# Self attention in causal form over contiguous heads, and maxima spread into the query stack by VectorE in all attention layers

### Which function is being tuned?

```python
def _L1_attn_ref(inputs, qkv_kernel, qkv_bias):
    b, s, e = inputs.shape                      # 8, 256, 128
    hidden, heads = (E, H)                      # 128, 16
    qkv = jnp.einsum('bse,ef->bsf', inputs, qkv_kernel) + qkv_bias
    qkv_heads = qkv.reshape(b, heads, s, -1)    # row 16*t + j of head h is part j of token 16*h + t
    q, k, v = jnp.split(qkv_heads, 3, axis=-1)
    scale = 1.0 / np.sqrt(2.0 * hidden)
    qk = jnp.einsum('bhse,bhte->bhst', q, k) * scale
    mask = jnp.triu(jnp.full((s, s), -jnp.inf, dtype=jnp.float32), k=1)
    attn = jax.nn.softmax(qk + mask, axis=-1)
    out = jnp.einsum('bhst,bhte->bhse', attn, v).reshape(b, s, e)
    return out

x = x + _L0_attn_ref(_layernorm(x, axis=-1), ...)
x = x + _L0_xattn_ref(_layernorm(x, axis=-1), ctx_1024, ctx_1024, mask_1x1xSxS2_bk0, ...)
x = x + _L0_ffn_ref(_layernorm(x, axis=-1), ...)
x = x + _L1_attn_ref(_layernorm(x, axis=-1), ...)
x = x + _L1_xattn_ref(_layernorm(x, axis=-1), ctx_1024, ctx_1024, pos_S2, ...)
x = x + _L1_ffn_ref(_layernorm(x, axis=-1), ...)
```

### What was edited?

In self attention the causal tiling of the second cross attention is used. The DMAs bring the pairs of parts into a buffer of their own, and four VectorE copies a step put them into the stacks with each head contiguous, in an order in which the first 128 columns are the first 8 tokens of a head. The masks shrink to two 128 x 128 triangles. In all three attention layers the maxima are transposed by TensorE to 48 rows and copied by ScalarE, and VectorE then spreads these rows over all 16 heads of the query stack (rows 64 to 111), where selector rows in the key stack, written once per layer, pick the three rows of a head. The operands of the score matmuls are 64 rows for the maxima and 112 for the exponentials (96 and 128 before).

```diff
--- before
+++ after
...
-    i = np.arange(SEQ)
-    tok = (i % 16) * 16 + i // 16
+    tok = (p % 8) * 16 + p // 8
     hide = np.where(tok[None, :] > tok[:, None], HIDDEN_SCORE, 0)
-    put("head_mask_q", hide.reshape(2, 128, SEQ).transpose(1, 0, 2).reshape(128, -1))
-    put("head_mask_k", hide.T.reshape(2, 128, SEQ).transpose(1, 0, 2).reshape(128, -1))
+    put("own_tri_q", hide)
+    put("own_tri_k", hide.T)
...
     c0["mask_k"] = keep("mask_k", [128, 512], BF16)
     c1["tri_q"], c1["tri_k"] = tri("tri_q"), tri("tri_k")
-    own["mask_q"] = keep("head_mask_q", [128, 2, 512], BF16)
-    own["mask_k"] = keep("head_mask_k", [128, 512], BF16)
+    own["tri_q"], own["tri_k"] = tri("own_tri_q"), tri("own_tri_k")
...
-                for dst, src in ((c1["tri_q"], "tri_q"), (c1["tri_k"], "tri_k"), (seg_mask_b, "seg_mask")):
+                for dst, src in ((c1["tri_q"], "tri_q"), (c1["tri_k"], "tri_k"),
+                                 (own["tri_q"], "own_tri_q"), (own["tri_k"], "own_tri_k"), (seg_mask_b, "seg_mask")):
                     for i in range(4):
                         dve.tensor_copy(dst[:, i, :], mask_of[src])
-                for i in range(2):
-                    dve.tensor_copy(own["mask_q"][:].rearrange("p q (i k) -> p q i k", i=2)[:, :, i, :],
-                                    mask_of["head_mask_q"].rearrange("p (q k) -> p q k", q=2))
-                dve.tensor_copy(own["mask_k"][:], mask_of["head_mask_k"])
...
-    causal = layer == "cross1"
+    causal = layer != "cross0"
...
+    fill[ROWS + 2].append(("spread", 1, 0))
     EARLY_PAIRS = 1 if own_kv else 6
     fill[3].append(("stack", 2, 0))
     if own_kv:
         fill[ROWS] += [("v_flat", 2, 0), ("stack", 2, 1)]
+        fill[12].append(("permute", 2, 0))
...
-    USES = {"proj": 1, "rows": 0 if own_kv else 1, "norm": 1, "v_rows": 1, "oT": 1, "y": 0 if own_kv else 1}
+    USES = {"proj": 1, "rows": 1, "norm": 1, "v_rows": 1, "oT": 1, "y": 0 if own_kv else 1}
...
+            by_col = sb("by_col", [48, 2, 16, SEQ], BF16)
...
-            peak_rows = sb("peak_rows", [48, TURN, SEQ], BF16)
             oT = sb("oT", [128, TURN, SEQ])
+        peak_rows = sb("peak_rows", [48, TURN, SEQ], BF16)
+        picked = sb("picked", [48, HEADS])
+        pick = sb("pick", [48, HEADS, 16], BF16)
...
-        peak_in = [sem(f"peak_in{p}") for p in range(TURN)]
-        PEAK_DMAS = 16 * (6 if own_kv else 1)
+        peak_rows_ready, peaks_spread, picks_ready = sem("peak_rows_ready"), sem("peaks_spread"), sem("picks_ready")
+        permuted = sem("permuted")
...
-            if own_kv:
-                first = HEADS * lo + h
-                return stack[:, p, :, :].rearrange("p a n -> p (a n)")[:, first:first + HEADS * (n - 1) + 1:HEADS]
             return stack[:, p, h, lo:lo + n]
...
-                        if n == 0 and (s[0] is not None or s[1] >= TURN):
+                        if own_kv:
+                            if n == 0 and not_first(s):
+                                sp.wait_ge(permuted, after(s, 2, 0))
+                                sp.sem_inc(passed_sp, 1)
+                        elif n == 0 and (s[0] is not None or s[1] >= TURN):
...
-                            sp.dma_start(q_stack[8 * i:8 * i + 8, b, :, :], part[:, c, 0, :]).then_inc(stack_in[b], 16)
-                            sp.dma_start(k_stack[8 * i:8 * i + 8, b, :, :], part[:, d, 1, :]).then_inc(stack_in[b], 16)
+                            q_to = by_col[8 * i:8 * i + 8, 0, :, :] if own_kv else q_stack[8 * i:8 * i + 8, b, :, :]
+                            k_to = by_col[8 * i:8 * i + 8, 1, :, :] if own_kv else k_stack[8 * i:8 * i + 8, b, :, :]
+                            sp.dma_start(q_to, part[:, c, 0, :]).then_inc(stack_in[b], 16)
+                            sp.dma_start(k_to, part[:, d, 1, :]).then_inc(stack_in[b], 16)
...
-                    elif what == "parts" and own_kv:
-
-                        sp.wait_ge(peak_ready, after(s, 1, 1))
-                        for n in range(3):
-                            row = q_stack[96 + n:97 + n, b, :, :].rearrange("o a n -> o (a n)")
-                            for q in range(2):
-                                sp.dma_start(row[:, 128 * HEADS * q:128 * HEADS * (q + 1)], peak_part[:, b, q, n, :])\
-                                   .then_inc(peak_in[b], 16)
...
-                    if own_kv:
-                        out = out.rearrange("p (b r h) -> p b h r", b=2, h=HEADS)
-                        src = src.rearrange("p (b h r) -> p b h r", b=2, h=HEADS)
                     act.activation(out, src, ACT.Copy).then_inc(T_ready, 1)
...
-                            act.activation(vT[:], misc[:, 0:SEQ], ACT.Identity, bias=w["bias"][:, 2:3]).then_inc(v_ready, 1)
+                            act.activation(vT[:].rearrange("p (r f h) -> p h f r", f=2, h=HEADS),
+                                           misc[:, 0:SEQ].rearrange("p (h f r) -> p h f r", f=2, h=HEADS), ACT.Identity,
+                                           bias=w["bias"][:, 2:3]).then_inc(v_ready, 1)
...
-                    elif what == "rows" and not own_kv:
+                    elif what == "rows":
                         act.wait_ge(misc_full, m(1))
                         act.activation(peak_rows[:, b, :], misc_b[0:48, :], ACT.Copy).then_inc(misc_free, 1)
                         act.wait_ge(misc_free, m(2))
-                        act.dma_start(q_stack[96:99, b, :, :], peak_rows[:, b, :]).then_inc(peak_in[b], 16)
+                        act.sem_inc(peak_rows_ready, 1)
...
-                            act.activation(oT[:, b, :, :], misc[:, 0:SEQ].rearrange("p (j r) -> p j r", r=16), ACT.Copy)\
+                            act.activation(oT[:, b, :, :].rearrange("p j (f r) -> p f j r", f=2),
+                                           misc[:, 0:SEQ].rearrange("p (f j r) -> p f j r", f=2, j=16), ACT.Copy)\
                                .then_inc(misc_free, 1)
...
+                rows = ident[0:48, :].rearrange("k (n h) -> k h n", n=8)
+                link(dve.reduce_sum(picked[:], rows[:, :, 0:3], AX.X))
+                link(dve.tensor_scalar(pick[:], picked[:].unsqueeze(2).broadcast_to([48, HEADS, 16]), -1.0, None, ALU.mult))
+                for p in range(TURN):
+                    dve.tensor_copy(k_stack[64:112, p, :, :].rearrange("k h (t r) -> k h t r", r=16),
+                                    pick[:].unsqueeze(2).broadcast_to([48, HEADS, 16, 16])).then_inc(picks_ready, 1)
...
+                    elif what == "permute":
+                        if s[0] is not None or s[1] >= TURN:
+                            dve.wait_ge(probs_free, after((s[0], s[1] - TURN), NEXP, NEXP + RING))
+                        dve.wait_ge(stack_in[b], after_turn(s, STACK_DMAS, STACK_DMAS))
+                        for i, to in enumerate((q_stack, k_stack)):
+                            for f in range(2):
+                                ins = dve.tensor_copy(to[0:48, b, :, 128 * f:128 * f + 128].rearrange("p h (j r) -> p h j r", r=8),
+                                                      by_col[:, i, :, :].rearrange("p j (h f r) -> p f h j r", f=2, r=8)[:, f])
+                            ins.then_inc(permuted, 1)
...
+                    elif what == "spread":
+                        dve.wait_ge(peak_rows_ready, after(s, 1, 1))
+                        dve.tensor_copy(q_stack[64:112, b, :, :], peak_rows[:, b, :].unsqueeze(1).broadcast_to([48, HEADS, SEQ]))\
+                           .then_inc(peaks_spread, 1)
...
-                                first = HEADS * 128 * kh + h
-                                ins = nc.tensor.transpose(misc[:, c:c + 8], v_flat[:, first:first + HEADS * 127 + 1:HEADS], ident[0:8, 0:8])
+                                first = HEADS * kh + h
+                                ins = nc.tensor.transpose(misc[:, c:c + 8], v_flat[:, first:first + 32 * 127 + 1:32], ident[0:8, 0:8])
...
-                            pe.wait_ge(stack_in[b], after_turn(s, STACK_DMAS, STACK_DMAS))
+                            if own_kv:
+                                pe.wait_ge(permuted, after(s, 2, 2))
+                            else:
+                                pe.wait_ge(stack_in[b], after_turn(s, STACK_DMAS, STACK_DMAS))
...
-                            lhs = heads_of(q_stack, b, h0 + i, 128 * qh, 128)[0:96]
...
-                                ins = mm(heads[:, i, k0:k0 + wide], lhs, heads_of(k_stack, b, h0 + i, k0, wide)[0:96],
+                                ins = mm(heads[:, i, k0:k0 + wide], lhs, heads_of(k_stack, b, h0 + i, k0, wide)[0:64],
...
-                            pe.wait_ge(peak_in[b], after_turn(s, PEAK_DMAS, PEAK_DMAS))
+                            pe.wait_ge(peaks_spread, after(s, 1, 1))
+                            if not not_first(s):
+                                pe.wait_ge(picks_ready, TURN)
...
-                                    ins = mm(out[:, 256 * k2:256 * k2 + 256], heads_of(k_stack, b, h0 + i, 128 * k2, 128),
```

(15 more changed lines are left out.)

### What does the profiler show before the change?

How to read it: one execution, slowest core, us unless ns; L and a number is a source line. 1 busy time by engine, 2 the same in 40 slices (tenths; PEclk the granted TensorE clock), 3 DMA queues, 4 the chain that set the end, 5 groups by cost and what they waited for, 6 DMA issues and landing times. The chain is left out here.

```text
span 1887.1 us, 27059 instructions
## 1 busy us (share of the span) xinstructions
PE 1463.2 (78%) x9209; PEld 833.0 (44%) x9209; DVE 812.4 (43%) x2075; ACT 682.4 (36%) x1468; POOL 367.2 (19%) x451
## 2 busy tenths in 40 slices
PE   2699999638788747999757999999996367777465
PEld 1376776414344425666523334333332244454233
DVE  7476765324335256666522122222221243433565
ACT  1266666213333346777511221222212122323121
POOL 0477787111101032111210000000000110100100
PEclk9799999768989978999955566676667577877687
DMA  4200000031321130000012220222200223221000
GB/s 121 19 2 0 0 0 2 23 34 18 30 23 20 16 89 1 1 0 1 0 20 20 21 21 11 21 20 21 22 4 6 39 25 29 27 25 18 1 1 22
DMA packets 81036, 36.44 MB, mean 19 GB/s; under 512 B 30217, under 2 KB 77888, under 8 KB 80832
## 3 DMA queue, kind: packets, MB, share of 16 engines
q1 hardware_dynamic: 80144, 35.06, 14.9%
q10 hardware_dynamic: 816, 0.39, 0.2%
HBM read 12.83 MB, written 1.05 MB: 7 GB/s over the span
## 5 line engine op out<-in xcount | busy, mean ns | idle before, releaser
L1034 ACT ACTIVATE cross_probs<-cross_scores_exp 128x1024 f32<-128x1024 f32 (+1 forms) x128 | 117.3, 918 | 287.3 <-PE cross_scores_exp L1231 148.3
L1094 DVE TENSOR_REDUCE cross_peak<-cross_scores_max 128x2 f32<-128x512 f32 (+1 forms) x224 | 146.0, 685 | 142.9 <-PE cross_scores_max L1198 141.3
L1094 DVE TENSOR_REDUCE self_peak<-self_scores_max 128x2 f32<-128x512 f32 x128 | 88.5, 691 | 234.7 <-PE self_scores_max L1198 234.7
L1198 PE MATMUL self_scores_max<-k_stack,q_stack 96*128 96x256 bf16 x256 | 142.0, 644 | 0.0
L1220 PE MATMUL self_scores_exp<-q_stack,k_stack 128*128 128x256 bf16 x256 | 140.6, 639 | 0.0
L1034 ACT ACTIVATE self_probs<-self_scores_exp 128x1024 f32<-128x1024 f32 x64 | 65.6, 1025 | 199.3 <-PE self_scores_exp L1220 199.3
L1584 DVE TENSOR_TENSOR moe_h_low<-moe_h,moe_h_high 128x512 fp32r<-128x512 f32 x128 | 88.1, 689 | 75.7 <-ACT moe_h_high L1572 75.2
L516 POOL TENSOR_TENSOR seg_swapped<-seg_swapped,table 128x256 f32<-128x256 f32 x128 | 100.0, 781 | 66.5 <-DVE seg_swapped L622 66.5
L564 ACT ACTIVATE seg_probs<-seg_scores,seg_neg_peak 128x80 f32<-128x80 f32 x256 | 80.5, 327 | 81.5 <-DVE seg_neg_peak L625 81.5
L968 POOL TENSOR_TENSOR cross_full<-cross_term 128x256 f32<-128x256 f32 x32 | 23.2, 725 | 397.5 <-DVE cross_term L1089 397.5
L1569 ACT ACTIVATE moe_h<-moe_h,b 128x512 f32<-128x512 f32 x128 | 84.7, 662 | 38.2 <-PE moe_h L1616 33.1
(11 more groups left out here) (379 smaller groups left out, 3068.1 us busy)
## 6 DMA issues: line engine op xcount, KB each, us to landing
q_stack<-cross_part SPq DMA_DIRECT2D x96, 64.0 KB
k_stack<-cross_part SPq DMA_DIRECT2D x96, 64.0 KB
moe_raw<-in_L_ffn_W SPq DMA_DIRECT2D x16, 256.0 KB, 3.1
q_stack<-self_part SPq DMA_DIRECT2D x48, 64.0 KB
k_stack<-self_part SPq DMA_DIRECT2D x48, 64.0 KB
self_yT<-self_oT SPq DMA_DIRECT2D x128, 8.0 KB
seg_w_qkv<-in_L_attn_W_qkv SPq DMA_DIRECT2D x1, 1536.0 KB
self_v_flat<-self_vT SPq DMA_DIRECT2D x8, 128.0 KB
```

Of the source, the lines that this page charges most:

```text
L1034: act.activation(probs[:, n % RING, 0:cols], p2[n % 2][:, 0:cols], ACT.Exp, scale=score_scale).then_inc(exp_done, 1)
L1094: dve.reduce_max(peak[:, b, qh, h:h + nh], p1[n % 2][:].rearrange("p (h k) -> p h k", h=nh), AX.X)\
L1198: ins = mm(heads[:, i, k0:k0 + wide], lhs, heads_of(k_stack, b, h0 + i, k0, wide)[0:96], start=False, stop=(i == nh - 1 and k0 + wide == k ...
```

### How fast was the old version?

| what | value |
|---|---|
| median time of three runs | 1890.23 us |
| the profiled execution's own time | 1887.1 us (its span) |
| TensorE matmul busy | 1463.2 us, 78% |
| VectorE busy | 812.4 us, 43% |
| ScalarE busy | 682.4 us, 36% |
| GpSimd busy | 367.2 us, 19% |

### What did the forecast say?

The prediction took self attention to be TensorE-bound (busy 55.2 of 57 us) and both cross layers to wait for the maxima's DMA. Its sum was 1890 - 200 (self) - 50 (cross) + 15 (preparation) = 1655 us, range 1600 to 1710.

### Did it help?

Change in run time: -1.6%.

The kernel after takes 1857.97 us (median of four runs, 1854.2 to 1862.37 us) against 1888.33 us for the kernel before on the same chip: a ratio of 0.984 (95% interval 0.981 to 0.987). It is 30 us faster, where 235 us were forecast, and the time lies outside the range. The profiled execution has a span of 1858.8 us.

What follows compares the result with a forecast made beforehand.

Steps and rivals of the forecast that it cites:

- TensorE's 88 us of waiting for the DMA of the maxima: Both cross layers: TensorE waits 44.2 and 43.8 us for that DMA; a VectorE spread replaces it, saving 50 us.
- The sentence on the clock: Cross layers: a TensorE that idles less may be granted less clock, 0.67 in self against 0.78 in cross.
- Self attention's period: Self attention, TensorE-bound: the second cross attention's tiling cuts a step to about 32 us; eight steps at 25 us save 200.
- VectorE's new work: Priced at the fill's rate: 3.5 us for a spread of 4,096 elements, 7 us a step for the permuting copies.
- the feared way to a slower kernel: VectorE's slow strided copies block the next maxima: self back at 57 us, cross gain lost, 1900 us; slower by over 0.5%: 0.03.
- 15 us for new preparation: Three layers write selector rows before their first step, at most 3 x 3.5 us a layer on VectorE, partly hidden: 15 us.

### Why was the prediction wrong?

The forecast was 1655 us: 200 us saved in self attention, 50 us in the cross layers, 15 us lost to new preparation. Measured: 1858 us, 30 us less than before. In what follows, a layer's period is the time from one of its eight steps to the next.

The main cause: the spread of the maxima by VectorE makes the kernel some 80 to 85 us slower in the two cross layers, because it takes away an idle time of TensorE that did no harm and lets another one arise in front of work that then runs at half the clock and on which the next step depends. With the DMA of the maxima put back in these layers alone the kernel took 1773.2 us, and their periods were 34.0 and 30.4 us instead of 39.7 and 37.2 us. The second cause: self attention saved 99 us over its seven periods, half of the forecast.

- **TensorE's 88 us of waiting for the DMA of the maxima, of which 50 us were to be saved.** This step failed. The idle time was real and went away, but the layer did not run at TensorE's pace. Its loop is: stack transfers, first maxima of that step, projections, next stack transfers. The transfers hold that loop for some 17 us a step, and the wait for the maxima lay under them. Without it TensorE only arrives at the maxima early and waits 7.5 us there, in the step looked at. That much would leave the period as it was. It grows because the granted clock falls in the wait from 1.00 to 0.50, and the work behind it ran 14.25 us at 0.50: it is now the maxima and projections, which lead to the next transfers (19.2 us instead of 12.3 us), and before the change it was exponentials, which ran while the transfers were under way and which no transfer waits for. Two opposite edits to the kernel after show it. Matmuls added in the wait, whose result nobody reads, kept the clock at 1.00 in nearly all steps and brought the kernel to 1797.3 us; an added wait before the exponentials, at the old place, brought it to 1792.3 us. Neither changes what the transfers move. With a third fewer stack transfers it took 1708.2 us, which shows that they are part of the loop. The two edits give back 61 and 66 us; what makes up the other 20 us or so was not taken apart.
- **The sentence on the clock** ("A TensorE that idles less may also be granted less clock") was part of the reason to count 50 of the 88 us. Its condition never came about: over the seven periods TensorE idled 8.6 instead of 7.9 us a step in the first cross layer and 9.6 instead of 8.4 us in the second. The clock did fall, from 0.88 to 0.79 and from 0.77 to 0.68 in the mean, and it was lost to idling: with the added matmuls, in the same layers, it was 0.99 and 0.96. Why self attention before had only 0.62 although TensorE was busy 95% of the time was not tried. The Trainium skill ("TensorE: Matmul & The Clock Gate", section "HAM oscillation — how this bites in real kernels") describes the same pattern, a DMA wait in every round after which the next round starts slow; the trace agrees, with 14.25 us at 0.50 behind a wait of 7.5 us.
- **Self attention's period, which was to fall from 57.4 to 32 us and save 200 us.** Less work for TensorE was the right lever: its busy time fell by 24 us a step, from 54.6 to 30.5 us, but the period only to 43.4 us. What failed is the step that took the period over from the second cross layer, where TensorE is busy for 22.7 us of 30.4 us at a mean clock of 0.78. In self attention it is busy for 30.5 us at a mean clock of 0.61 (at 0.78 that would be some 24 us, an estimate from these numbers), and it idles 12.8 us a step instead of 7.7 us there. Two things behind this idle time were left out. One is again the loop through the transfers: 16.9 us pass between the bulk of the issues and the permuting copies (1212.7 to 1229.6 us), and a third fewer transfers gave back 4.6 us a step. The other is the order in VectorE's queue: the normalisation stands behind permuting copies that wait for DMAs, so TensorE stood still for 10.2 us and ran 32 value transposes only afterwards. With the copies moved behind the normalisation the period was 38.9 us and the kernel took 1821.8 us. The rest, up to 32 us, was not taken apart. In the kernel after, 18.4 us of the step shown ran at a clock of 0.50; an attempt to keep it up with 48 added matmuls a step failed (1886.9 us), as the clock fell within 5 us of the last of them.
- **VectorE's new work** was priced at the rate of a float32 fill: 3.5 us for a spread, 7 us for the permuting copies of a step. They take 1.22 and 2.7 us. The Trainium skill ("VectorE: DVE Perf Modes", section "What auto-detection actually checks") has 16-bit tensors with unit step run in faster modes; the trace agrees, with 3.4 elements per ns and partition for the spread and 3.0 for the permuting copies, against 1.2 for the fill. So the feared way to a slower kernel, slow copies, was not what hurt: fast copies can hurt when others wait behind them in the queue, and when they remove a wait.
- **15 us for new preparation.** The selector rows cost 1.22 us a copy on VectorE, three copies a layer, 11 us in all instead of 31 us at most. Whether they lengthen the kernel was not tried; the starts and ends of all stages together are 18 us shorter, though the first cross layer's first maxima came 5.5 us later.

### What carries over to other kernels?

Before counting an idle time as a gain, follow the loop of one step through its transfers, and ask what the engine meets next: if a transfer is still under way, the wait only moves. Ask also which work comes behind the moved wait, as TensorE can work at half its clock there, 14 us long in this kernel; an unavoidable wait belongs in front of work that nothing waits for. And an instruction that waits for a DMA should stand in its engine's queue behind everything that doesn't need it.

### What did the runs show of the hardware?

- The clock did not come back after a fixed stretch of work: behind the wait it stayed at 0.50 for 7.6 us in the second cross layer before and for 14.25 us in the same layer after, each time with TensorE over 94% busy. With a third fewer stack transfers it fell in a wait of 3.2 to 3.5 us, which had gaps of 1.1 and 0.6 us in the 8 us ahead of it.
- With 48 dense matmuls added ahead of 32 transposes of 8 x 8 elements, the clock was at 1.00 in the 10.4 us of added matmuls shown and fell while the transposes ran, 3.66 us without a gap. In each of the eight steps of that layer it fell within 5 us of the last added matmul, in four steps in the transposes and otherwise right behind them. The Trainium skill ("TensorE: Matmul & The Clock Gate", section "Part 4: PE-mode transpose") says that transposes don't count for the clock as matmuls do; this trace agrees as far as it goes, as what follows the transposes was not varied.
- The twelve stack transfers of a step move 768 KB at some 52 GB/s with a share of 0.65 of the DMA engines while they run. In the step of the kernel after, their traffic ends by 1575.5 us, but TensorE's next weight load starts at 1577.50 us, 2.0 us later.
